# Attention scores of an adaLN block: nine 8-row products in one 72-row matmul, or three passes of four concurrent 32-row tiles

### Which function is being tuned?

```python
x = hidden_states                                  # (1, 2048, 128) float32
mod = (silu(c) @ wmod).reshape(1, 6, 1, -1)        # sa, ca, ga, sb, cb, gb
h = layernorm(x) * (1 + ca) + sa
q, k, v = h @ Wq + bq, h @ Wk + bk, h @ Wv + bv    # 16 heads of 8 columns
q, k = rope(q), rope(k)                            # interleaved halves
probs = softmax(q @ k.T / sqrt(8))                 # per head, 2048 x 2048
x = x + ga * (probs @ v)
h = layernorm(x) * (1 + cb) + sb
# routing weights w of 8 experts from sigmoid(h @ Wr / temperature)
x = x + gb * sum_e w[e] * ((silu(h @ Wg[e]) * (h @ Wu[e])) @ Wd[e])
```

### What does the change do?

Each operand sits in 32-row bands of the array: bands 0 and 1 for the exponential tiles, 2 and 3 for the maximum tiles. A score is now three accumulated passes over 24 rows (25 with the shift), one for each portion of the moving operand, so a step issues 24 score matmuls instead of 8. The moving operand has three times the columns in SBUF, and its rows come from two DRAM scratch tensors laid out in portions. All eight banks hold scores: four for exponentials, four for maxima. The context of a step goes into an exponential bank that was just read. ScalarE copies that bank to SBUF after each step (`evacuate`), GpSimd adds up the four copies of a unit (`add_part`), and VectorE transposes the sum. SyncE's loop over pairs is unrolled, bv is added to x instead of v, the prologue is reordered, and dummy matmuls (`spin`) are added at its start and between its maximum tiles. What runs behind the steps is the same.

```diff
+def exp_bank(k, half, lane):
+    return 1 + 2 * half if lane else 2 * ((k + half) % 2)
+def exp_slot(k, half, lane):
+    return 3 * half if half == lane else 1 + (k + half) % 2
+def key_tile(g, half, lane):
+    return NT // 2 * lane + 2 * g + half
+def context_bank(k, last):
+    return SPARE if last and k > LONE else 2 * (k % 2)
...
+            def spin(count):
+                for _ in range(count):
+                    mm(ps[:, 3, :], warm[:, 0:P], warm[:], start=True, stop=True)
...
-            def score(tile, mu, i):
+            def max_pass(mu, half, g):
                 b = mu // NT % 2
-                if i % 2 == 0 and not (isinstance(tile, int) and tile == 0):
-                    pe.wait_ge(m_done, 2 * tile + i // 2 - 1)
-                mm(ps[:, MB + i, :], qk_q[0:ROWS, b, mu % NT * P:(mu % NT + 1) * P],
-                   qk_k[0:ROWS, b, i * BANK:(i + 1) * BANK], start=True, stop=True).then_inc(m_full, 1)
+                for lane in (2, 3):
+                    row = LANE * lane
+                    ins = mm(ps[:, MB + 2 * half + lane - 2, :], held[row:row + BLOCK, b, mu % NT * P:(mu % NT + 1) * P],
+                             lanes_m(b)[row:row + BLOCK, g, half * BANK:(half + 1) * BANK], start=(g == 0), stop=(g == SPLITS - 1))
+                    if g == SPLITS - 1:
+                        ins.then_inc(m_full, 1)
+            def pair_free(tile, half):
+                if tile > 0:
+                    pe.wait_ge(m_done, 2 * tile + half - 1)
...
-                    for i in range(NB):
-                        q = NB * k + i
-                        kt = UNIT * g + i
...
-                        mm(ps[:, exp_bank(q, last), :], qk_k[0:ROWS_E, b, kt * P:(kt + 1) * P],
-                           qk_q[0:ROWS_E, b, j * BANK:(j + 1) * BANK], start=True, stop=True).then_inc(s_full, 1)
-                        if do_max:
-                            score(PAIR * p + mu, mu, i)
+                    for half in range(2):
+                        if not first or k > 0:
+                            pe.wait_ge(p_done, NB * step - 1 + half)
+                        for part in range(SPLITS):
+                            for lane in (half, 1 - half):
+                                if (half == 1 and lane == 0 and part == 0 and (not first or k > 1)
+                                        and not (last and k > LONE + 1)):
+                                    pe.wait_ge(ev_done, step - 1)
+                                kt = key_tile(g, half, lane)
+                                row = LANE * lane
+                                ins = mm(ps[:, exp_bank(k, half, lane), :],
+                                         held[row:row + ROWS_E, b, kt * P:(kt + 1) * P],
+                                         lanes_e(b)[row:row + ROWS_E, j, part, :],
+                                         start=(part == 0), stop=(part == SPLITS - 1))
+                                if part == SPLITS - 1:
+                                    ins.then_inc(s_full[lane], 1)
+                            if do_max:
+                                if part == 0:
+                                    pair_free(PAIR * p + mu, half)
+                                max_pass(mu, half, part)
...
+            def evacuate(p, k, issued, bank, first):
+                unit, ul, g = PAIR_UNITS * p + k // UNIT, k // UNIT, k % UNIT
+                act.wait_ge(pv_done, issued)
...
+                nc.scalar.copy(out, ps[:, bank, 0:P]).then_inc(ev_done, 1)
...
+            def add_part(unit, e, i):
+                pool.wait_ge(ev_done, UNIT * unit + i + 2)
+                if i > 0:
+                    pool.wait_ge(add_ok, ADDS * unit + i)
+                nc.gpsimd.tensor_tensor(acc[:, e, :], acc[:, e, :], pv_part[:, (e + i) % 2, :],
+                                        ALU.add).then_inc(add_ok, 1)
...
-                dve.wait_ge(pv_done, UNIT * (unit + 1))
+                dve.wait_ge(add_ok, ADDS * (unit + 1))
...
-                nc.vector.transpose(ctxT[:, e, :], ps[:, ACC, 0:P]).then_inc(ctxT_ok, 1)
+                nc.vector.transpose(ctxT[:, e, :], acc[:, e, :]).then_inc(ctxT_ok, 1)
```

More of the change, by code:

```diff
@@ L40 @@
 PRO = 7
+SPIN = 2
 PQ = PAIR * NB
[L42 to L45, removed]
+MB = 4
+SPARE = 7
+LONE = PAIR - PRO
 PSLOTS = 16
+HALF = S // 2
+ADDS = UNIT - 1
 SHIFT = TPB * 16
-SET = 2 * SPLITS * 16
+SET_M = 10 * 16
+SET_E = 4 * 16
 POOL_REST = (0, 1, 2, 5, 6, 7)
@@ L186, in adaln_block @@
         v_ok = sem("v_ok")
-        vg_ok = sem("vg_ok")
+        xb_ok = sem("xb_ok")
         vh_ok = sem("vh_ok")
-        split_out = sem("split_out")
         keys0 = sem("keys0")
-        query0 = sem("query0")
-        query0_rest = sem("query0_rest")
-        heads = [sem("heads_even"), sem("heads_odd")]
+        keys0_held = sem("keys0_held")
+        query0 = [sem(f"query0_{n}") for n in range(NB)]
+        query0_moved = [sem(f"query0_moved{n}") for n in range(NB)]
+        scratch = sem("scratch")
+        heads_m = [sem("heads_m_even"), sem("heads_m_odd")]
+        heads_e = [sem("heads_e_even"), sem("heads_e_odd")]
         shift = [sem("shift_even"), sem("shift_odd")]
-        s_full = sem("s_full")
+        s_full = [sem("s_full_lane0"), sem("s_full_lane1")]
         p_done = sem("p_done")
@@ L244, in split_done @@
                 sp.wait_ge(part3, i + 1)
[L246 to L287, removed]
+            def stay(lane):
+                return slice(LANE * lane, LANE * lane + BLOCK)
@@ new lines, in query_moved, with max_rows @@
+            def query_moved(source, rows_of, b, lane, n, blocks, done):
+                size = SPLITS * BANK
+                src = source[rows_of, n:n + blocks].rearrange("d n j c -> d (n j c)")
+                dst = moved[stay(lane), b, n * size:(n + blocks) * size]
+                sp.dma_start(dst, src.unsqueeze(1).broadcast_to([HD, SPLITS, blocks * size])).then_inc(done, 16)
+            def max_rows(h, b):
+                for lane in (2, 3):
+                    keys_moved(k_dram, head_columns(h), b, lane, heads_m[b])
+                    for n in range(NB):
+                        query_held(q_dram, head_columns(h), b, lane, n, heads_m[b])
@@ L299, in _ @@
[L299 to L305, removed]
@@ L306, in _, with first_queries, query_out @@
-            sp.dma_start(rank_sb[:], rank).then_inc(f_in, 16)
+                    sp.dma_start(rows[:, :, cc, :],
+                                 mTs[32 * cc:32 * cc + 2 * SPLITS * TPB, e, :]).then_inc(shift[e], 16)
+            def first_queries(n):
+                split_done(NB + n)
+                for lane in (2, 3):
+                    query_held(parts_q, first_head, 0, lane, n, query0[n])
+            def query_out(n):
+                sp.dma_start(q_dram[:, n], parts_q[:, n]).then_inc(scratch, 16)
@@ new lines, in _ @@
+            first_head = slice(0, HD)
+            sp.wait_ge(pad_ok, 4)
+            for lane in (2, 3):
+                split_done(2 * lane - 3)
+                keys_moved(parts_k, first_head, 0, lane, keys0)
+            first_queries(0)
+            for lane in (0, 1):
+                keys_held(parts_k, first_head, 0, lane, keys0_held)
+            for lane in (0, 1):
+                query_moved(parts_q, first_head, 0, lane, 0, 1, query0_moved[0])
+            first_queries(1)
+            sp.dma_start(k_dram, parts_k[:]).then_inc(scratch, 16)
@@ new lines, in _, with expert_weights @@
+            first_queries(2)
+            query_out(0)
+            query_out(1)
+            first_queries(3)
+            query_out(2)
+            query_out(3)
+            shift_rows(0, 0)
+            for n in range(1, NB):
+                for lane in (0, 1):
+                    query_moved(parts_q, first_head, 0, lane, n, 1, query0_moved[n])
+            sp.wait_ge(scratch, 16 * (NB + 1))
+            def expert_weights():
+                sp.dma_start(wd_sb[:], wd.rearrange("e i d -> i e d")).then_inc(wd_in, 16)
+                sp.dma_start(wg_sb[:], wg.rearrange("e d i -> d e i")).then_inc(f_in, 16)
+                sp.dma_start(wu_sb[:], wu.rearrange("e d i -> d e i")).then_inc(f_in, 16)
+                sp.dma_start(wr_sb[:], wr).then_inc(f_in, 16)
+                sp.dma_start(temp_sb[:, 0:1], temp.rearrange("(a b) -> a b", a=1).broadcast_to([P, 1])).then_inc(f_in, 16)
+                sp.dma_start(rank_sb[:], rank).then_inc(f_in, 16)
@@ L308, in pair @@
             def pair(p, first=False, last=False):
                 for ul in range(PAIR_UNITS):
-                    if ul == 0 and not first:
-                        sp.wait_ge(p_done, 2 * p * NT * NB)
-                        head_rows(2 * p + 1, 1)
+                    if not last or ul < PAIR_UNITS - 1:
+                        shift_rows(PAIR_UNITS * p + ul + 1, ul + 1)
+                    if ul == 0:
+                        if not first:
+                            sp.wait_ge(p_done, 2 * p * NT * NB)
+                        max_rows(2 * p + 1, 1)
@@ L319, in _ @@
```

(119 more changed lines are left out.)

176 lines of the change are left out of this document (97 added, 79 removed).

### What does the profiler show before the change?

How to read it: one execution, slowest core, us unless ns; L and a number is a source line. 1 busy time by engine, 2 the same in 40 slices (tenths; PEclk the granted TensorE clock), 3 DMA queues, 4 the chain that set the end, 5 groups by cost and what they waited for, 6 DMA issues and landing times.

```text
span 898.8 us, 27199 instructions
## 1 busy us (share of the span) xinstructions
PE 866.2 (96%) x10772; PEld 465.8 (52%) x10772; DVE 758.3 (84%) x1146; ACT 573.4 (64%) x1100; POOL 126.2 (14%) x458
## 2 busy tenths in 40 slices
PE   5789999999999999999999999999999999999897
PEld 3334555555555555555555555555555555565464
DVE  6886888888888888888888888888888888868866
ACT  3425777777777777777777777777777777752221
POOL 4632111111111111111111111111111111210000
PEclk9867999999999999999999999999999999999999
DMA  5342010101010101010101010100010100000000
GB/s 173 86 115 66 2 29 2 29 2 29 2 29 2 29 2 29 2 28 2 28 2 29 2 28 2 28 2 28 2 28 2 28 3 2 3 2 0 13 13 24
DMA packets 21054, 20.82 MB, mean 23 GB/s; under 512 B 6054, under 2 KB 17640, under 8 KB 20952
## 3 DMA queue, kind: packets, MB, share of 16 engines
q1 hardware_dynamic: 19796, 18.56, 7.4%
q10 hardware_dynamic: 1156, 0.72, 0.3%
HBM read 14.30 MB, written 4.19 MB: 21 GB/s over the span
## 4 chain that ended last, share of the span: by engine, by line
PE 90%; DVE 5%; issue 1%; ACT 1%; DMA 1%; POOL 1%; SPq 0%; ACTq 0%; POOLq 0%; DVEq 0%
PE ps L1025 29%; PE ps L1066 28%; PE ps L994 25%; PE ps L1112 2%; PE ps L1098 2%; PE ps L1099 2%; PE ps L942 1%; DVE o_sb L878 1%; DVE m_part L685 1%; DMA w_sb<-in_L_attn_Wk_dram 0%; PE ps L951 0%; PE ps L932 0%; ACT hT L500 0%; POOL probs L370 0%; SPq L296 0%
## 5 line engine op out<-in xcount | busy, mean ns | idle before, releaser
L685 DVE TENSOR_REDUCE m_part<-ps 128x1 f32<-128x1024 f32 x512 | 606.9, 1217 | 87.8 <-PE ps L994 87.0
L555 ACT ACTIVATE probs<-ps 128x512 f32<-128x512 f32 x1024 | 529.7, 602 | 213.9 <-PE ps L1066 213.8
L994 PE MATMUL ps<-qk_k,qk_q 72*128 72x512 bf16 x1024 | 393.6, 388 | 3.0 <-DVE m_part L685 2.4
L1066 PE MATMUL ps<-qk_q,qk_k 75*128 75x512 bf16 x1024 | 390.4, 385 | 0.9 <-DMA qk_q<-mTs 0.9
L1025 PE MATMUL ps<-probs,v_head 128*32 128x128 f32 x8192 | 278.4, 277 | 0.0
L1025 PEld LDWEIGHTS ps<-probs,v_head 128*32 128x32 f32 x8192 | 209.1, 110 | 109.5 <-ACT probs L555 79.9
L1066 PEld LDWEIGHTS ps<-qk_q,qk_k 75*128 75x128 bf16 x1024 | 100.2, 98 | 147.6 <-issue 52.4
L994 PEld LDWEIGHTS ps<-qk_k,qk_q 72*128 72x128 bf16 x1024 | 100.9, 99 | 100.3 <-DVE m_part L685 7.4
L411 POOL TENSOR_TENSOR m_split<-m_max,zeros 128x4 bf16<-128x4 f32 x64 | 12.8, 201 | 564.2 <-DVE m_max L693 564.2
L567 ACT ACTIVATE sg<-ps 128x512 f32<-128x512 f32 x32 | 19.0, 597 | 66.1 <-PE ps L1099 66.0
L1112 PEld LDWEIGHTS ps<-wd_sb,hh 128*128 128x128 f32 x256 | 32.8, 191 | 21.6 <-issue 12.8
(11 more groups left out here) (117 smaller groups left out, 252.4 us busy)
## 6 DMA issues: line engine op xcount, KB each, us to landing
qk_q<-qk_split_scratch SPq DMA_DIRECT2D x45, 96.0 KB
qk_k<-qk_split_scratch SPq DMA_DIRECT2D x45, 96.0 KB
qk_q<-mTs SPq DMA_DIRECT2D x256, 0.8 KB
qk_split_scratch<-parts SPq DMA_DIRECT2D x8, 384.0 KB, 3.7
x_sb<-_attn_hidden_states_dram SPq DMA_DIRECT2D x4, 256.0 KB, 4.6
probs<-in_cos_dram SPq DMA_DIRECT2D x4, 256.0 KB, 7.2
probs<-in_sin_dram SPq DMA_DIRECT2D x4, 256.0 KB, 7.9
out_dram<-o_sb SPq DMA_DIRECT2D x4, 256.0 KB, 2.3
```

The costliest lines, as they stand in the source:

```text
L555: nc.scalar.activation(probs[:, q % PSLOTS, :], ps[:, exp_bank(q, last), :], ACT.Exp, scale=SCALE).then_inc(p_done, 1)
L685: nc.vector.tensor_reduce(m_part[:, mu // UNIT % 2, mu % UNIT, half:half + 1], ps[:, bank:bank + 2, :].rearrange("p a n -> p (a n)"), AX_X ...
L994: mm(ps[:, MB + i, :], qk_q[0:ROWS, b, mu % NT * P:(mu % NT + 1) * P], qk_k[0:ROWS, b, i * BANK:(i + 1) * BANK], start=True, stop=True).th ...
L1066: mm(ps[:, exp_bank(q, last), :], qk_k[0:ROWS_E, b, kt * P:(kt + 1) * P], qk_q[0:ROWS_E, b, j * BANK:(j + 1) * BANK], start=True, stop=Tru ...
```

### How fast was the old version?

| what | value |
|---|---|
| median of 3 runs | 903.39 us (900.52 to 905.26) |
| profiled execution | 900.6 us, its span 898.8 us |
| TensorE (PE) busy | 866.2 us, 96% |
| VectorE (DVE) busy | 758.3 us, 84% |
| ScalarE (ACT) busy | 573.4 us, 64% |
| GpSimd (POOL) busy | 126.2 us, 14% |
| PE in the chain that ended last | 90% |

### What happened to the run time?

Run time went down by 7.6%.

| what | before | after |
|---|---|---|
| median | 902.43 us (4 runs) | 834.5 us (833.08 to 836.0, 4 runs) |
| ratio after to before | | 0.9245, 95% interval 0.9212 to 0.9279 |
| span of the profiled execution | 898.8 us | 833.9 us |

What follows compares the result with a forecast made beforehand. The prediction took TensorE to bound the 256 steps, with VectorE next after the change. From 903 us it took 56 for the steps and 4 for the prologue, giving 843 us, range 812 to 882.

Steps and rivals of the forecast that it cites:

- TensorE was the only bound before: In the 256 steps: TensorE busy for all 100 us from 400 to 500 us, VectorE for 88.09, ScalarE for 72.28.
- Four bands run side by side: Score passes in the steps: 24 passes on four row bands cost as much as six full ones, about 1.3 us.
- TensorE would need about 2.43 us per step: TensorE's own need per step after the change, 0.43 us less than the 2.86 us before.
- VectorE keeps its 2.52 us per step and takes over: In the steps: VectorE's 2.52 us of work is not reduced and comes next, so the 0.43 us can't all be kept.
- ring of three engines: In the steps: reduction frees banks, scores fill them, context waits between the halves; three engines within 0.2 us of each other.
- ScalarE needs about 2.3 us with its copy: In the steps: ScalarE's 2.07 us per step plus a copy of 128 columns, guessed at 0.2 to 0.3 us.
- 0.12 us per step for hand-overs: Allowance in the steps for hand-overs between engines, giving 2.64 us per step, 0.22 less, 56 us over 256 steps.
- The prologue gives 4 us: Before the steps: the new order and the dummy matmuls may give some 4 us.
- All 256 steps gain alike, and the experts' stage stays: The 0.22 us per step was counted over all 256 steps, 56 us; no change in the experts' stage.
- The strongest way to the other side: In the steps: only two bands run at once, scores 2.6 us, step 3.7, kernel about 1,120 us; chance of slower 0.11.

### Why was the prediction right?

The forecast was 843 us, with a range of 812 to 882; the kernel took 834.5 us, from 902.43. The main cause, shown: a step's 24 score passes of 24 or 25 rows run four at a time on four row bands. They take six slots of 0.21 to 0.22 us (a slot is the time from one start to the next) instead of the eight that single matmuls of 72 and 75 rows took. With the same instructions and banks put on two bands only, which reads half of the keys, the scores of a step took 5.23 us where four bands took 2.68, both at the 1.2 GHz level. At full clock twelve passes on two bands take 1.40 us up to the context, as long as 24 passes on four. The step went from 2.857 to 2.603 us. The steps with maximum tiles gave 66.8 us, where the two profiled spans differ by 64.9 us and the medians by 67.9; the other stages all but cancel.

- **TensorE was the only bound before.** Right. With half of the columns left out of the maximum's reduction, the kernel before the change took 901.44 us, ratio 0.9988 (0.9971 to 1.0006), though VectorE then had 194 us less to do from 80 to 660 us. ScalarE was not shortened there, but TensorE's starts leave no time over for a wait: eight scores with the change to the context take 1.85 us and the context 1.01, the whole step of 2.86 us.
- **Four bands run side by side, by the argument that they share neither rows nor banks.** Right, and the weakest step of the prediction, since no row of the kernel before showed row bands. The Trainium skill's page TensorEngine Tiling (Array Packing), section Key Properties, says that tiles work independently and can run weight loads and matmuls in parallel; the trace agrees, with four passes starting within 0.01 us.
- **TensorE would need about 2.43 us per step.** Right. With the reductions and the exponentials both halved, a step took 2.42 us, of which TensorE's scores with the change to the context took 1.40 us and the context 1.01.
- **VectorE keeps its 2.52 us per step and takes over.** Right in size: 564.29 us over 222.8 steps are 2.53 us, 97% of the time. The Trainium skill's page TensorEngine Tiling (Array Packing), section PSUM Bottleneck, says that tiling speeds up TensorE but not the evacuation of PSUM, and that the copy out of PSUM may become the bottleneck after a fourfold speed-up. The trace agrees in kind, at a smaller speed-up: the reductions, which read PSUM, take 525.9 of 580 us. But VectorE is not the only bound. With the reduction halved after the change, the kernel went only from 834.5 to 823.94 us and the step to 2.555 us. With the exponentials halved as well the kernel took 788.0 us, so the ring of TensorE and ScalarE lies right behind VectorE, as the prediction's ring of three engines had it. How the 2.603 us divide between the two was not tried.
- **ScalarE needs about 2.3 us with its copy.** Right: 500.62 us over 222.8 steps are 2.25 us, and one copy takes 0.28 us, where 0.2 to 0.3 had been guessed.
- **0.12 us per step for hand-overs.** Too much: 2.603 - 2.533 = 0.07 us. No row stood behind the 0.12, so that it came this near is luck. It is the term that was mis-sized: 0.05 us times 256 are 13 us, of which VectorE's own 0.01 us more per step took back 3 and the end of the kernel 6.
- **The prologue gives 4 us.** The two profiled executions differ by 4.1 us, at a granted clock of 0.91 over the first 80 us instead of 0.79. That this is the change's doing is not shown. The same new prologue brought the first exponential score at 58.0 us in the kernel after the change, but at 59.5 and 67.5 us in the two runs that only reordered the passes of the steps; the kernel before had it at 62.2 us. Whether the order or the dummy matmuls help was not tried apart.
- **All 256 steps gain alike, and the experts' stage stays.** Out by 6 us together. The last seven steps have no maximum tiles; they took 16.8 us before and 20.3 us after, where a step's scores are now twelve passes on two bands, 1.47 us instead of 1.03 us for four full matmuls. The experts and the end took 2.6 us more (101.0 to 103.6 us), for which no cause was sought; in the run of the kernel before with the reduction halved they took 102.3 us, so a part of that may be chance.

The strongest way to the other side, that only two bands would run at once, did not happen. The run that forced two bands shows that it would have cost twice the score time, and in that run the clock as well.

The chain that ended last (90% TensorE) and TensorE's busy share (97% of the span, and all but all of the steps) still name TensorE after the change. They do not show that VectorE and the ring with ScalarE hold it up: a matmul is shown with 0.38 us where the next starts after 0.22, so a short gap lies under the tail of the one before. The times per step and the runs with shortened instructions show it.

### What carries over to other kernels?

Splitting one matmul of 72 rows into three accumulated passes of 24 rows, and running passes of four products side by side on separate row bands, paid here although it tripled the instructions; count slots (six instead of eight), not instructions. Before trusting such a gain, divide each other engine's busy time by the steps: the gain ended here near the next of them (2.53 us, where TensorE alone would allow 2.42), and hand-overs added 0.07 us. Look for stretches in which only some of the bands have work: the last seven steps, with passes on two bands, became slower. To find the bound afterwards, shorten one engine's instructions at a time; if little comes back, shorten the next as well.

### What did the runs show of the hardware?

Passes for different row bands did not start in program order. Issued as three passes of one band, then three of the next, two exponential and two maximum passes still started together in each slot, and the step took 2.615 us against 2.603. The Trainium skill's page TensorE: Matmul & The Clock Gate, section The mechanism, says that matmuls start and end strictly in program order; in this trace two maximum passes, which stand no earlier than seventh in their half, started at 421.33 us, 0.02 us after the first two exponential passes and before the other four. In the run on two bands the first maximum pass, third in the program, likewise started 0.01 us after the first pass and 0.39 us before the second (999.70, 999.71 and 1,000.10 us). The measurement differs from the page, and it decides.

On two bands TensorE was busy for all of 1,700 us and its granted clock stayed at 0.50, the 1.2 GHz level; on four bands it was 1.00, 2.4 GHz, from 80 to 660 us. There it had been 0.50 from 61 to 66 us, early in the steps, and rose with passes on four bands running. On two bands it was already 0.50 before the steps, from 72 us on, where passes on one band and dummy matmuls over all 128 rows kept TensorE busy without a gap; from 1,910 us on, in the experts' matmuls over all 128 rows, it was 0.99. So the time of the run on two bands, 2,011.74 us, holds two effects, twice the slots and half the clock. Why the clock stayed low is left open.
